# A transformer layer on eight cores: row statistics two blocks ahead, no barrier before attention, three half-row buffers

## The chip, the cores and the metric

The kernel runs on the 8 cores of one Trainium2 chip. Every core runs the same program on its own share of the tokens. The metric is the device time of the slowest core, in microseconds.

## The reference

One pre-norm layer: attention with grouped heads, then a gated feed-forward network with FP8 weights.

```python
def _layernorm(x, axis=-1, eps=1e-5):
    m = jnp.mean(x, axis=axis, keepdims=True)
    v = jnp.var(x, axis=axis, keepdims=True)
    return (x - m) / jnp.sqrt(v + eps)

# x: (4, 4096, 2048) f32; H, KVH, DH = 16, 4, 128; I = 6144
# attention, of the normed x
q = _rmsnorm((x @ Wq).reshape(b, s, H, DH), q_gamma)
k = _rmsnorm((x @ Wk).reshape(b, s, KVH, DH), k_gamma)
v = (x @ Wv).reshape(b, s, KVH, DH)
scores = where(causal, q @ k.T * DH ** -0.5, min)      # k, v repeated 4 times
out = (softmax(scores) @ v) @ Wo + x                    # x: the normed x
# feed-forward, of the normed x; weights cast to float8_e4m3
gate = silu((x @ gate_w) * gate_scale)
up = (x @ up_w) * up_scale
y = ((gate * up) @ down_w) * down_scale
# the layer
x = x + attention(_layernorm(x))
x = x + ffn(_layernorm(x))
```

## The kernel before

Two cores share one sequence: each computes keys and values of all 4096 tokens, and queries, attention and feed-forward of half of the rows. Stage one takes x in 32 row blocks of 128 x 2048 through three buffers; VectorE takes a block's statistics and applies them, TensorE transposes the block, VectorE and ScalarE each evacuate half of it, and keys and values follow for every four blocks. A second program block starts when all engines are through with the first: 32 attention slots (two heads, 512 query rows each), whose matmuls are interleaved with fillers: queries, output projection, and, in slots 30 and 31, the transposes of the second norm's half rows. These half rows are read back from DRAM (`x1d`) by ScalarE's DMA queue into two buffers. The feed-forward runs in two halves of 1024 tokens: 24 gate and up slices, then 24 down blocks; their weights come in by GpSimd's queue, which converts them to FP8 on the way. The semaphore waits of each engine's program set the order.

Of the kernel before, what the change touches and what calls it, by code (L numbers as in the profile page):

```python
# [34 lines left out]
def slot_keys(g):  # L35
    return n_keys(g // 8)
# [150 lines left out]
def _build():  # L187
# [126 lines left out]

    with nc.Block() as blk:  # L315
# [17 lines left out]

        @blk.gpsimd
        def _(pool):
            pool.dma_start(out=ident[:, :], in_=idm).then_inc(cast_in, 16)
# [14 lines left out]

        @blk.tensor
        def _(pe):
            def transposes(n):
# [67 lines left out]
        @blk.vector  # L422
        def _(dve):
            dve.memset(ones[:, :], 1.0)
            dve.memset(eps5[:, :], 1e-5)
            dve.memset(eps8[:, :], 1e-8).then_inc(d_const, 1)

            def stats(n):
                dve.wait_ge(x_in[n % 3], 16 * (n // 3 + 1))
                if n:  # L430
                    dve.wait_ge(d_stat, n)
                for j in range(4):
                    dve.bn_stats(bnp[:, 6 * j:6 * j + 6], xrow[n % 3][:, j * 512:(j + 1) * 512]).then_inc(d_bn, 1)
                r = 4 * tile_of(n // 4) + n % 4
                dve.wait_ge(d_bn, 4 * n + 4)
                dve.bn_aggr(mv[:, 2 * r:2 * r + 2], bnp[:, :]).then_inc(d_stat, 1)

            def apply(n):
                r = 4 * tile_of(n // 4) + n % 4
                dve.wait_ge(a_rstd, n + 1)  # L440
                if n >= 2:
                    dve.wait_ge(t_tp, n - 1)
                dve.tensor_scalar(xn[n % 2][:, :], xrow[n % 3][:, :], mv[:, 2 * r:2 * r + 1], rstd[:, r:r + 1],
                                  ALU.subtract, ALU.mult).then_inc(d_apply, 1)

            def evacuate(n):
                u, i = divmod(n, 4)
                dve.wait_ge(t_tp, n + 1)
                if u >= 3:
                    dve.wait_ge(t_v, 4 * (u - 2))  # L450
                if u in (4, 6):
                    dve.wait_ge(xs_out[0 if u == 4 else 1], 16)
                dst = XT[u % 3][:, :].rearrange("p (dc t) -> p dc t", dc=DC)
                dve.tensor_copy(dst[:, 0:8, i * 128:(i + 1) * 128], blocks8(tpA)).then_inc(d_evac, 1)

            def khat_of(u, kvh):
                c = KVH * u + kvh
                dve.wait_ge(a_kr, c + 1)
                t = tile_of(u)
                dve.scalar_tensor_tensor(khat[:, kvh * S + t * 512:kvh * S + (t + 1) * 512], KVB[kvh], gg[:, 0:1],  # L460
                                         krs[c % 2][:, :], ALU.mult, ALU.mult).then_inc(d_khat, 1)

            stats(0)
            for n in range(4):
                apply(n)
                stats(n + 1)
                if n == 0:
                    dve.wait_ge(const_in, 96)
                    dve.tensor_tensor(gg[:, :], gq[:, :], gk[:, :], ALU.mult)
                    dve.tensor_tensor(gqB[:, :], gqB[:, :], gkB[:, :], ALU.mult).then_inc(d_gam, 1)  # L470
                    dve.wait_ge(d_gam, 1)
                    dve.tensor_reduce(gmax[:, :], gqB[:, :], AX.X, ALU.max, apply_absolute_value=True).then_inc(d_gam, 1)
                    dve.wait_ge(d_gam, 2)
                    dve.tensor_scalar(biasC[:, :], gmax[:, :], -(128.0 ** 0.5), C_OFF, ALU.mult, ALU.add).then_inc(d_gam, 1)
                    dve.wait_ge(d_gam, 3)
                evacuate(n)
            for u in range(NT):
                n = 4 * u + 4
                ahead = u + 1 < NT
                if ahead:  # L480
                    apply(n)
                    stats(n + 1)
                    evacuate(n)
                khat_of(u, 0)
                if ahead:
                    apply(n + 1)
                    stats(n + 2)
                    evacuate(n + 1)
                khat_of(u, 1)
                if ahead:  # L490
                    apply(n + 2)
                    stats(n + 3)
                    evacuate(n + 2)
                khat_of(u, 2)
                if ahead:
                    apply(n + 3)
                    if u + 2 < NT:
                        stats(n + 4)
                khat_of(u, 3)
                if ahead:  # L500
                    evacuate(n + 3)
            dve.tensor_scalar(ra[:, :], rstd[:, :], 1.0, None, ALU.add)
            dve.tensor_tensor(rb[:, :], mv[:, :].rearrange("p (r two) -> p r two", two=2)[:, :, 0], rstd[:, :], ALU.mult)

        @blk.scalar
        def _(act):
            def std(n):
                r = 4 * tile_of(n // 4) + n % 4
                act.wait_ge(d_stat, n + 1)
                if n == 0:  # L510
                    act.wait_ge(d_const, 1)
                act.activation(out=lnv[:, r:r + 1], in_=mv[:, 2 * r + 1:2 * r + 2], func=AF.Ln,
                               bias=eps5[:, 0:1], scale=1.0).then_inc(a_ln, 1)
                act.wait_ge(a_ln, n + 1)
                act.activation(out=rstd[:, r:r + 1], in_=lnv[:, r:r + 1], func=AF.Exp, scale=-0.5).then_inc(a_rstd, 1)

            def evacuate(n):
                u, i = divmod(n, 4)
                act.wait_ge(t_tp, n + 1)
                if u >= 3:  # L520
                    act.wait_ge(t_v, 4 * (u - 2))
                if u in (4, 6):
                    act.wait_ge(xs_out[0 if u == 4 else 1], 16)
                dst = XT[u % 3][:, :].rearrange("p (dc t) -> p dc t", dc=DC)
                act.activation(out=dst[:, 8:16, i * 128:(i + 1) * 128], in_=blocks8(tpB), func=AF.Copy).then_inc(a_evac, 1)

            def square(u, kvh):
                c = KVH * u + kvh
                act.wait_ge(t_k, c + 1)
                if c >= 2:  # L530
                    act.wait_ge(t_ks, c - 1)
                act.activation(out=ksq[c % 2][:, :], in_=KVB[kvh], func=AF.Square).then_inc(a_sq, 1)

            def key_std(u, kvh):
                c = KVH * u + kvh
                act.wait_ge(t_ks, c + 1)
                act.activation(out=KSB[c % 2], in_=KSB[c % 2], func=AF.Ln, bias=eps8[:, 0:1], scale=1.0 / 128).then_inc(a_kl, 1)
                act.wait_ge(a_kl, c + 1)
                if c >= 2:
                    act.wait_ge(d_khat, c - 1)  # L540
                act.activation(out=krs[c % 2][:, :], in_=KSB[c % 2], func=AF.Exp, scale=-0.5).then_inc(a_kr, 1)

            def value(u, j):
                kb = 4 * tile_of(u) + j
                act.wait_ge(t_v, 4 * u + j + 1)
                act.activation(out=vtok[:, kb * 512:(kb + 1) * 512], in_=KVB[j], func=AF.Copy).then_inc(a_v, 1)

            std(0)
            for n in range(4):
                std(n + 1)  # L550
                evacuate(n)
            for u in range(NT):
                n = 4 * u + 4
                ahead = u + 1 < NT
                square(u, 0)
                if ahead:
                    std(n + 1)
                square(u, 1)
                key_std(u, 0)
                if ahead:  # L560
                    evacuate(n)
                square(u, 2)
                if ahead:
                    std(n + 2)
                key_std(u, 1)
                if ahead:
                    evacuate(n + 1)
                square(u, 3)
# [772 lines left out]
```

## Time and profile before

| | before |
|---|---|
| timed runs, median of 3 | 3755.69 us (3416.09 to 4004.83) |
| profiled execution | 3387.84 us |
| its span, slowest core | 3386.3 us (cores: 3359.6 to 3386.3) |
| TensorE matmul busy | 3254.3 us (96%) |
| VectorE busy | 1147.8 us (34%) |
| ScalarE busy | 1005.5 us (30%) |
| GpSimd busy | 353.3 us (10%) |
| mean granted TensorE clock, by core | 0.990 to 0.994 |

The span counts from the first to the last instruction of the core. TensorE is busy for nearly all of it, so what matters are the stretches in which it waits, and what ends each wait.

### The profile page before, as it was taken

Reading aid. Unit: us, or ns where it says so; the run is one execution under the profiler, and the core shown is the slowest. Engines: PE = TensorE matmul, PEld = TensorE weight load, DVE = VectorE, ACT = ScalarE, POOL = GpSimd, SP = SyncE. Lnnn points to the kernel's source line nnn. Section 1 sums busy time; section 2 is a strip of 40 time slices with the busy share of each in tenths; the row PEclk is TensorE's granted clock in tenths of the full one; section 3 lists DMA queues with packets and bytes.
Section 4 is the critical chain, followed back from the end, with each engine's and each line's share of the span. In section 5 each row is a group of like instructions: output and inputs, shape, how many; then the busy total and the mean of one; then the engine's idle time right before and its main releaser. Section 6 shows DMA issues by size and latency. Waiting matters only on the chain.

```text
span 3386.3 us, 44182 instructions; the slowest of 8 cores (3359.6 to 3386.3 us)
## 1 busy us (share of the span) xinstructions
PE 3254.3 (96%) x15808; PEld 1501.4 (44%) x15808; DVE 1147.8 (34%) x1833; ACT 1005.5 (30%) x1195; POOL 353.3 (10%) x286
## 2 busy tenths in 40 slices
PE   5998999999999988999999999989999999999999
PEld 2444444444444433444444444434444444444444
DVE  5562777777777763111211110101211111110111
ACT  2442777788888872000001000000000100010000
POOL 1000012211111101111111000000000000000000
PEclk9999999999999998999999999999999999999999
DMA  9443756622222155567656664895566666654664
GB/s 221 141 154 73 151 146 174 176 88 88 102 86 75 63 103 87 73 57 100 95 49 53 75 44 57 95 100 82 73 39 39 38 38 38 44 38 43 100 96 76
DMA packets 334500, 293.66 MB, mean 87 GB/s; under 512 B 206288, under 2 KB 284496, under 8 KB 321360
## 3 DMA queue, kind: packets, MB, share of 16 engines
q0 software_dynamic: 284320, 146.98, 42.8%
q1 hardware_dynamic: 45360, 127.08, 11.6%
q10 hardware_dynamic: 4608, 16.78, 1.8%
q8 instruction: 133, 2.18, 0.3%
q14 instruction: 79, 0.65, 0.1%
HBM read 483.90 MB, written 54.53 MB: 159 GB/s over the span
## 4 chain that ended last, share of the span: by engine, by line
PE 82%; issue 2%; ACT 2%; DMA 2%; DVE 2%; DVEq 0%; ACTq 0%; POOLq 0%
PE psS L990 20%; PE psS L996 20%; PE psS L1022 9%; PE psS L918 6%; PE psAV L934 6%; PE psF L847 6%; PE psF L864 5%; PE psF L1022 5%; PE psAV L1022 5%; ACT pr L1218 1%; DMA dbuf<-dw 1%; DMA yrow<-x1d 1%; PE psF L878 0%; DVE pr L1073 0%; DVE av L1095 0%
## 5 line engine op out<-in xcount | busy, mean ns | idle before, releaser
L990 PE MATMUL psS<-yT,gbuf 128*128 128x512 bf16 x3072 | 696.5, 380 | 1.0 <-DVE yT L1127 1.0
L996 PE MATMUL psS<-yT,ubuf 128*128 128x512 bf16 x3072 | 694.4, 379 | 0.0
L1218 ACT ACTIVATE pr<-psS,biasC 128x1024 bf16<-128x1024 f32 (+3 forms) x640 | 622.9, 985 | 181.8 <-PE psS L918 161.1
L1281 ACT ACTIVATE gact<-psS,gs_sb 128x512 bf16<-128x512 f32 x192 | 131.9, 687 | 1589.1 <-PE psS L990 1589.1
L990 PEld LDWEIGHTS psS<-yT,gbuf 128*128 128x128 fp8e4 x3072 | 300.7, 98 | 363.2 <-issue 4.0
L996 PEld LDWEIGHTS psS<-yT,ubuf 128*128 128x128 fp8e4 x3072 | 300.6, 98 | 362.4
L1089 DVE TENSOR_TENSOR acc<-acc,pr 128x1024 bf16<-128x1024 bf16 (+3 forms) x544 | 331.0, 608 | 118.8 <-ACT pr L1218 69.1
L918 PE MATMUL psS<-qh,khat 128*128 128x512 bf16 (+3 forms) x1280 | 341.5, 348 | 17.1 <-ACT pr L1218 12.2
L1169 DVE SCALAR_TENSOR_TENSOR fuse_lo<-psS,us_sb,gact 128x512 bf16<-128x512 f32 x128 | 96.1, 751 | 770.8 <-PE psS L996 770.8
L934 PE MATMUL psAV<-pr,vtok 128*128 128x512 bf16 (+3 forms) x1280 | 342.0, 349 | 12.7 <-DVE pr L1073 7.7
L864 PE MATMUL psF<-wos,at 128*128 128x512 bf16 x1024 | 266.8, 379 | 0.0
L847 PE MATMUL psF<-xnT,wqs 128*128 128x512 bf16 x960 | 257.6, 382 | 7.6 <-PEq L315 7.6
L1022 PE MATMUL psS<-dbuf,fuse_lo 128*128 128x512 fp8e4 x1024 | 228.9, 382 | 14.2 <-DMA dbuf<-dw 11.8
L1194 DVE TENSOR_TENSOR ot<-psS,dsB 128x512 f32<-128x512 f32 x32 | 22.1, 691 | 553.8 <-PE psS L1022 553.5
L934 PEld LDWEIGHTS psAV<-pr,vtok 128*128 128x128 bf16 x1280 | 121.7, 98 | 157.6 <-issue 26.8
L918 PEld LDWEIGHTS psS<-qh,khat 128*128 128x128 bf16 x1280 | 116.2, 98 | 155.9 <-issue 68.0
L774 POOL DMA_DIRECT2D gbuf<-gw x48 | 55.7, 1161 | 1187.4 <-PE psS L996 1133.1
L1169 DVE SCALAR_TENSOR_TENSOR fuse_hi<-psS,us_sb,gact 128x512 bf16<-128x512 f32 x64 | 48.0, 751 | 387.0 <-PE psS L996 387.0
L766 POOL TENSOR_SCALAR pc<-pc,ra,rb 128x512 f32<-128x512 f32 x64 | 150.0, 2347 | 161.4 <-DMA pc<-x 160.1
L1022 PEld LDWEIGHTS psS<-dbuf,fuse_lo 128*128 128x128 bf16 x1024 | 100.6, 98 | 137.9 <-issue 19.2
L864 PEld LDWEIGHTS psF<-wos,at 128*128 128x128 bf16 x1024 | 98.6, 98 | 109.2 <-issue 0.2
L847 PEld LDWEIGHTS psF<-xnT,wqs 128*128 128x128 bf16 x960 | 92.7, 98 | 107.2 <-issue 12.5
(95 smaller groups left out, 2316.2 us busy)
## 6 DMA issues: line engine op xcount, KB each, us to landing
xrow<-x SPq DMA_DIRECT2D x32, 1024.0 KB, 7.4
wqs<-wqd POOLq DMA_DIRECT2D x24, 1024.0 KB, 5.2
wos<-wod POOLq DMA_DIRECT2D x24, 1024.0 KB, 8.0
gbuf<-gw POOLq DMA_DIRECT2D x48, 512.0 KB, 10.2
ubuf<-uw POOLq DMA_DIRECT2D x48, 512.0 KB, 16.7
dbuf<-dw POOLq DMA_DIRECT2D x48, 512.0 KB, 10.4
pc<-x SPq DMA_DIRECT2D x64, 256.0 KB, 3.6
x1d<-pc SPq DMA_DIRECT2D x64, 256.0 KB, 2.4
```

Source lines behind the costliest of these rows:

```text
L766: pool.tensor_scalar(pc[p][:, :], pc[p][:, :], ra[:, r:r + 1], rb[:, r:r + 1], ALU.mult, ALU.subtract).then_inc(p_res, 1)
L847: mm = pe.matmul(psF[f % 2][:, :], wq_slice(g)[:, dc * 256 + hd * 128:dc * 256 + (hd + 1) * 128], XT[X_BUF[qc]][:, dc * 512:(dc + 1) * 512 ...
L864: mm = pe.matmul(psF[f % 2][:, :], at[chunk % 2][:, h * 512 + tok * 128:h * 512 + (tok + 1) * 128], wos[h // 8][:, (h % 8) * 512:(h % 8 + ...
L918: mm = pe.matmul(psS[e % 2][:, hd * 512 + c0:(hd + 1) * 512], khat[:, (hg // 2) * S + kb * 128:(hg // 2) * S + (kb + 1) * 128], qh[g % 3][ ...
L934: mm = pe.matmul(psAV[:, hd * 512 + c0:(hd + 1) * 512], vtok[:, kb * 512 + (hg // 2) * 128:kb * 512 + (hg // 2 + 1) * 128], pr[n % 4][:, h ...
L990: mm = pe.matmul(GB[n % 2], gbuf[w].bitcast(FP8)[:, dc * 256 + sub * 128:dc * 256 + (sub + 1) * 128], yT[2 * hf + tc2][:, dc * 512:(dc + 1 ...
L996: mm = pe.matmul(UB[n % 2], ubuf[w].bitcast(FP8)[:, dc * 256 + sub * 128:dc * 256 + (sub + 1) * 128], yT[2 * hf + tc2][:, dc * 512:(dc + 1 ...
L1022: mm = pe.matmul(bank[tb], fuse(i)[:, tb * 128:(tb + 1) * 128], dbuf[sl % 3].bitcast(FP8)[:, k * 512:(k + 1) * 512], start=ic == 0 and k = ...
L1089: dve.tensor_tensor(a, a, p, ALU.add).then_inc(d_sum, 1)
L1169: dve.scalar_tensor_tensor(fuse(icg)[:, tc2 * 512:(tc2 + 1) * 512], UB[n % 2], us_sb[:, icg:icg + 1], gact[n % 2][:, :], ALU.mult, ALU.mul ...
L1218: act.activation(out=pair(pr[n % 4][:, :])[:, :, c0:512], in_=pair(psS[e % 2][:, :])[:, :, c0:512], func=AF.Exp, bias=biasC[:, 0:1], scale ...
L1281: act.activation(out=gact[n % 2][:, :], in_=GB[n % 2], func=AF.Silu, scale=gs_sb[:, icg:icg + 1]).then_inc(a_silu, 1)
```

## The change

- Stage one: statistics are taken two row blocks ahead of the block that is applied, on VectorE, and the standard deviations likewise on ScalarE.
- The two program blocks are merged; the parts of the second follow those of the first on each engine, with waits for what they need. TensorE's first query waits for the last key sums to be read, and its first query sums for the last keys and values.
- The second norm has a third half-row buffer; loads and applies stand at other steps of slots 30 and 31, and fillers of slot 30 end later (`fill_done`).
- The gate and up loads of the second half's first two slices are issued one by one among the down blocks (after 8, 11, 14, 17) rather than as pairs (after 12, 16). The second gate and up pair of the first half waits for 15 applied half rows.

```diff
@@ fill_done
-    last = slot_keys(g) - (9 if g >= 30 else 2)
+    last = slot_keys(g) - (9 if g == 31 else 2)
@@ apply_step
-        return 30 + k // 6, fill_end(30 + k // 6, 2 + k % 6) - 3
-    return 31, 24 + k - 12
+        return 30 + k // 6, fill_end(30 + k // 6, 2 + k % 6) - min(7, k + 4)
+    return 31, 23 + 2 * (k - 12)
+def yrow_no(k):
+
+    return (k % 3, 16 * (k // 3 + 1)) if k < 16 else (k % 2, (96, 80)[k % 2] + 16 * ((k - 16) // 2 + 1))
+def yrow_free(k):
+
+    return k - 2 if k < 16 else max(k - 1, 16)
@@ buffers
-    yrow = [sb(f"yrow{i}", 1024, F32, (186 + 4 * i) * KB) for i in range(2)]
+    yrow = [sb(f"yrow{i}", 1024, F32, at_kb * KB) for i, at_kb in enumerate((186, 190, 168))]
...
@@ gpsimd
+            pool.wait_ge(t_v, 4 * NT)
             load_wo(0)
...
             pool.wait_ge(t_ring, score_entry(31, 31) + 1)
+            pool.wait_ge(d_apply2, 15)
             gate_up(0, 1)
...
                 for n in range(3, 24):
                     down(hf, n)
-                    if hf == 0 and n in (12, 16):
-                        gate_up(1, (n - 12) // 4)
+                    if hf == 0 and n in (8, 14):
+                        gate(1, (n - 8) // 6)
+                    if hf == 0 and n in (11, 17):
+                        up(1, (n - 11) // 6)
@@ tensor
+                if g == 0:
+
+                    pe.wait_ge(a_kr, KVH * NT)
...
             fill(q1, 16)
+
+            pe.wait_ge(d_khat, KVH * NT)
+            pe.wait_ge(a_v, 4 * NT)
             query_sums(0)
@@ vector, stage one
             stats(0)
+            stats(1)
             for n in range(4):
                 apply(n)
-                stats(n + 1)
+                stats(n + 2)
...
             for u in range(NT):
-                n = 4 * u + 4
-                ahead = u + 1 < NT
-                if ahead:
-                    apply(n)
-                    stats(n + 1)
-                    evacuate(n)
-                khat_of(u, 0)
...
+                for i in range(4):
+                    n = 4 * u + 4 + i
+                    if n < 4 * NT:
+                        apply(n)
+                    if n + 2 < 4 * NT:
+                        stats(n + 2)
+                    if i < 3 and n < 4 * NT:
+                        evacuate(n)
+                    khat_of(u, i)
+                if n < 4 * NT:
+                    evacuate(n)
@@ scalar, stage one
             std(0)
+            std(1)
             for n in range(4):
-                std(n + 1)
+                std(n + 2)
                 evacuate(n)
...
@@ scalar, load_row
                 if k == 0:
-                    act.wait_ge(t_fill, q_no(30) + 2)
+                    act.wait_ge(t_fill, q_no(31) + 2)
+                if k == 2:
+
+                    act.wait_ge(d_qh, NSLOT)
...
-                if k >= 2:
-                    act.wait_ge(d_apply2, k - 1)
-                act.dma_start(out=yrow[k % 2][:, :], in_=x1d[b * 128:(b + 1) * 128, h * 1024:(h + 1) * 1024]).then_inc(yr_in[k % 2], 16)
+                row = yrow_no(k)[0]
+                if k >= 3:
+                    act.wait_ge(d_apply2, yrow_free(k))
+                act.dma_start(out=yrow[row][:, :], in_=x1d[b * 128:(b + 1) * 128, h * 1024:(h + 1) * 1024]).then_inc(yr_in[row], 16)
...
+                    if (g, it) == (30, Q_STAT + 3):
+                        load_row(2)
+                    for k2 in range(3, 16):
+                        if apply_step(k2 - 3) == (g, it - 1):
                             load_row(k2)
```

## Rows read from the trace of the kernel before

**Rows 1.** Waits of TensorE over the span: releaser, us in total, times, longest us.
```profile
PE psS L363 <- DVE xn L443: 49.6, 11, 24.5
PE psF L878 <- DVE yn L1119: 16.3, 5, 9.5
...
PE psS L1022 <- DMA dbuf<-dw: 11.8, 1, 11.8
...
PE psF L847 <- PEq L315: 7.6, 1, 7.6
PE psF L878 <- DVE yT L1127: 3.0, 1, 3.0
```

**Rows 2.** The chain that ended last, its longest pieces: start us, us, what.
```profile
1212.31 13.76 DMA yrow<-x1d
1262.73 9.92 DMA yrow<-x1d
...
2192.66 38.38 DMA dbuf<-dw
```

**Rows 3.** DMA issues, page part 6: count, KB each, median us to landing.
```profile
xrow<-x SPq DMA_DIRECT2D x32, 1024.0 KB, 7.4
```

More of the change, by code:

```diff
@@ L313, in tile_of @@
         return NT - 1 - u
+    at = [sb("at0", DC * 512, BF16, 64 * KB), sb("at1", DC * 512, BF16, 112 * KB)]
+    wos = [sb(f"wos{i}", 8 * 512, BF16, (128 + 8 * i) * KB) for i in range(2)]
+    pr = [sb(f"pr{i}", 1024, BF16, (144 + 2 * i) * KB) for i in range(4)]
+    acc = [sb(f"acc{i}", 1024, BF16, (152 + 2 * i) * KB) for i in range(2)]
+    av = sb("av", 1024, F32, 156 * KB)
+    qraw = sb("qraw", 1024, F32, 160 * KB)
+    qsq = sb("qsq", 1024, BF16, 164 * KB)
+    qr = sb("qr", 1024, F32, 168 * KB)
@@ new lines, in _build @@
+    qh = [sb(f"qh{i}", 1024, BF16, at_kb * KB) for i, at_kb in enumerate((172, 174, 166))]
+    rl = sb("rl", 1024, F32, 176 * KB)
+    pc = [sb(f"pc{i}", 512, F32, (180 + 2 * i) * KB) for i in range(3)]
+    yrow = [sb(f"yrow{i}", 1024, F32, at_kb * KB) for i, at_kb in enumerate((186, 190, 168))]
+    yn = [sb(f"yn{i}", 1024, BF16, (194 + 2 * i) * KB) for i in range(4)]
+    yT = [sb(f"yT{i}", DC * 512, BF16, at_kb * KB) for i, at_kb in enumerate((80, 96, 64, 144))]
+    gbuf = [sb(f"gbuf{i}", DC * 256, U8, (160 + 8 * i) * KB) for i in range(2)]
@@ new lines, in _build @@
+    ubuf = [sb(f"ubuf{i}", DC * 256, U8, (164 + 8 * i) * KB) for i in range(2)]
+    fuse_lo = sb("fuse_lo", 32 * 1024, BF16, 0)
+    fuse_hi = sb("fuse_hi", 16 * 1024, BF16, 112 * KB)
+    gact = [sb(f"gact{i}", 512, BF16, (198 + i) * KB) for i in range(2)]
+    dbuf = [sb(f"dbuf{i}", 8 * 512, U8, (186 + 4 * i) * KB) for i in range(3)]
+    dsB = sb("dsB", D, F32, 80 * KB)
+    oc = [sb(f"oc{i}", 512, F32, (88 + 2 * i) * KB) for i in range(6)]
+    ot = [sb(f"ot{i}", 512, F32, (100 + 2 * i) * KB) for i in range(4)]
@@ new lines, in _build, with fuse @@
+    GB = bank[0:2]
+    UB = bank[2:4]
+    def fuse(i):
+        return fuse_lo[:, i * 1024:(i + 1) * 1024] if i < 32 else fuse_hi[:, (i - 32) * 1024:(i - 31) * 1024]
+    xr_in = [semaphore(f"xr_in{i}") for i in range(2)]
+    wo_in = [semaphore(f"wo_in{i}") for i in range(2)]
+    pc_in = [semaphore(f"pc_in{i}") for i in range(3)]
+    yr_in = [semaphore(f"yr_in{i}") for i in range(3)]
+    p_res = semaphore("p_res")
+    wq_out = [semaphore(f"wq_out{i}") for i in range(2)]
+    wq4_out = semaphore("wq4_out")
@@ new lines, in _build @@
+    wo_out = [semaphore(f"wo_out{i}") for i in range(2)]
+    t_fill = semaphore("t_fill")
+    t_ring = semaphore("t_ring")
+    t_av = semaphore("t_av")
+    a_ring = semaphore("a_ring")
+    a_log = semaphore("a_log")
+    a_ln2 = semaphore("a_ln2")
+    a_rstd2 = semaphore("a_rstd2")
+    d_fill = semaphore("d_fill")
+    d_qsq = semaphore("d_qsq")
+    d_qh = semaphore("d_qh")
+    d_mask = semaphore("d_mask")
+    d_sum = semaphore("d_sum")
+    d_av = semaphore("d_av")
+    d_at = semaphore("d_at")
@@ new lines, in _build, with piece @@
+    d_bn2 = semaphore("d_bn2")
+    d_mv2 = semaphore("d_mv2")
+    d_apply2 = semaphore("d_apply2")
+    def piece(w):
+        chunk, k = divmod(w, 16)
+        return 4 * chunk + k % 4, k // 4, w % 3
+    oc_in = [semaphore(f"oc_in{i}") for i in range(6)]
+    ds_in = semaphore("ds_in")
+    dw_in = [semaphore(f"dw_in{i}") for i in range(3)]
+    out_done = [semaphore(f"out_done{i}") for i in range(4)]
+    t_g = semaphore("t_g")
+    t_u = semaphore("t_u")
+    t_dn = semaphore("t_dn")
+    t_dws = semaphore("t_dws")
@@ L315, in _build, with out_at @@
+    a_silu = semaphore("a_silu")
+    d_fuse = semaphore("d_fuse")
+    d_mul = semaphore("d_mul")
+    d_out = semaphore("d_out")
+    def out_at(y):
+        hf, q = divmod(y, 32)
+        fc, tb = divmod(q, 8)
+        return 8 * hf + tb, fc
     with nc.Block() as blk:
@@ L332, in _, with store @@
                     sp.dma_start(out=xnd[1 if n == 12 else 0], in_=XT[(n // 4 - 2) % 3][:, :]).then_inc(xs_out[n // 20], 16)
+            def store(w):
+                ob, cb, p = piece(w)
+                sp.wait_ge(d_fill, wo_no(w) + 1)
+                sp.dma_start(out=x1d[ob * 128:(ob + 1) * 128, cb * 512:(cb + 1) * 512], in_=pc[p][:, :]).then_inc(x1_out[p], 16)
+            for g in range(8):
+                if g in (2, 3):
+                    sp.wait_ge(wq4_in[g - 2], 16)
+                    sp.dma_start(out=wqd[g], in_=wq_slice(g)[:, :]).then_inc(wq4_out, 16)
+                else:
+                    sp.wait_ge(wq_in[g % 2], 16 if g < 2 else 16 * (g // 2))
+                    sp.dma_start(out=wqd[g], in_=wq_slice(g)[:, :]).then_inc(wq_out[g % 2], 16)
@@ new lines, in _ @@
+            for w in range(64):
+                if w in (0, 16):
+                    i = w // 16
+                    sp.wait_ge(t_fill, q_no(8 * i + 7) + 2)
+                    sp.wait_ge(xs_out[1 - i], 16)
+                    sp.dma_start(out=XT[1 + i][:, :], in_=xnd[i]).then_inc(xr_in[i], 16)
+                ob, cb, p = piece(w)
+                if w >= 3:
+                    sp.wait_ge(x1_out[p], 16 * (w // 3))
+                    sp.wait_ge(d_bn2, w - 2)
+                r = own_row(ob)
+                sp.dma_start(out=pc[p][:, :], in_=x[r * 128:(r + 1) * 128, cb * 512:(cb + 1) * 512]).then_inc(pc_in[p], 16)
+                if w < 16 and w % 4 == 1:
+                    for h in range(2):
+                        sp.wait_ge(wo_in[h], 16 * (w // 4 + 1))
+                        sp.dma_start(out=wod[w // 4, h], in_=wos[h][:, :]).then_inc(wo_out[h], 16)
+                if w >= 2:
+                    store(w - 2)
@@ new lines, in _, with final @@
+            store(62)
+            store(63)
+            def final(y):
+                ob, fc = out_at(y)
+                sp.wait_ge(d_out, y + 1)
+                sp.dma_start(out=out[ob * 128:(ob + 1) * 128, fc * 512:(fc + 1) * 512], in_=ot[y % 4][:, :]).then_inc(out_done[y % 4], 16)
+            for p in range(3):
+                sp.wait_ge(x1_out[p], 16 * ((63 - p) // 3 + 1))
+            sp.wait_ge(t_u, 2 * NICG)
+            sp.dma_start(out=dsB[:, :], in_=dsc.broadcast_to([128, D])).then_inc(ds_in, 16)
@@ L334, in _ @@
+            for y in range(64):
+                ob, fc = out_at(y)
+                if y >= 6:
+                    sp.wait_ge(d_out, y - 5)
+                sp.dma_start(out=oc[y % 6][:, :], in_=x1d[ob * 128:(ob + 1) * 128, fc * 512:(fc + 1) * 512]).then_inc(oc_in[y % 6], 16)
+                if y >= 4:
+                    final(y - 4)
+            for y in range(60, 64):
+                final(y)
+            for i in range(4):
+                sp.wait_ge(out_done[i], 16 * 16)
         @blk.gpsimd
@@ new lines, in load_wo @@
+            def load_wo(cb):
+                if cb:
+                    pool.wait_ge(t_fill, wo_no(4 * cb - 1) + 1)
+                c = cb % 4
+                for h in range(2):
+                    if cb < 4:
+                        if cb:
+                            pool.wait_ge(wo_out[h], 16 * cb)
+                        pool.dma_start(out=wos[h][:, :],
+                                       in_=wo[h * 1024:(h + 1) * 1024, c * 512:(c + 1) * 512].rearrange("(hd p) f -> p hd f", p=128)
+                                       ).then_inc(wo_in[h], 16)
+                    else:
+                        if cb == 4:
+                            pool.wait_ge(wo_out[h], 64)
+                        pool.dma_start(out=wos[h][:, :], in_=wod[c, h]).then_inc(wo_in[h], 16)
@@ new lines, in residual, with gate @@
+            def residual(w):
+                ob, cb, p = piece(w)
+                r = own_row(ob)
+                if w == 0:
+                    pool.wait_ge(d_gam, 5)
+                pool.wait_ge(pc_in[p], 16 * (w // 3 + 1))
+                pool.tensor_scalar(pc[p][:, :], pc[p][:, :], ra[:, r:r + 1], rb[:, r:r + 1],
+                                   ALU.mult, ALU.subtract).then_inc(p_res, 1)
+            def gate(hf, ich):
+                c = hf * ICH + ich
+                if c >= 2:
+                    pool.wait_ge(t_u, 4 * (c - 1))
+                pool.dma_start(out=gbuf[ich % 2].bitcast(FP8)[:, :],
+                               in_=gw[:, ich * 256:(ich + 1) * 256].rearrange("(dc p) f -> p dc f", p=128)
+                               ).then_inc(gu_in[ich % 2], 16)
@@ new lines, in up, with gate_up, down @@
+            def up(hf, ich):
+                c = hf * ICH + ich
+                if c >= 2:
+                    pool.wait_ge(t_u, 4 * (c - 1))
+                pool.dma_start(out=ubuf[ich % 2].bitcast(FP8)[:, :],
+                               in_=uw[:, ich * 256:(ich + 1) * 256].rearrange("(dc p) f -> p dc f", p=128)
+                               ).then_inc(gu_in[ich % 2], 16)
+            def gate_up(hf, ich):
+                gate(hf, ich)
+                up(hf, ich)
+            def down(hf, n):
+                sl = 24 * hf + n
+                fc, ic = divmod(n, 6)
+                if sl < 3:
+                    pool.wait_ge(t_fill, tp_no(31) + 1)
+                else:
+                    fc3, ic3 = divmod(sl - 3, 6)
+                    if ic3 == 5:
+                        pool.wait_ge(t_dn, 8 * fc3 + 8)
+                    else:
+                        pool.wait_ge(t_dws, 5 * fc3 + ic3 + 1)
+                pool.dma_start(out=dbuf[sl % 3].bitcast(FP8)[:, :],
+                               in_=dw[ic * 1024:(ic + 1) * 1024, fc * 512:(fc + 1) * 512].rearrange("(k p) f -> p k f", p=128)
+                               ).then_inc(dw_in[sl % 3], 16)
@@ new lines, in _ @@
+            pool.wait_ge(t_v, 4 * NT)
+            load_wo(0)
+            load_wq(4)
+            load_wq(5)
+            for g in range(3, NSLOT):
+                if g + 3 < NSLOT:
+                    load_wq(g + 3)
+                if g >= 8:
+                    residual(2 * g - 16)
+                    residual(2 * g - 15)
+                    if g % 2:
+                        load_wo((g - 7) // 2)
+                if g == 30:
+                    pool.wait_ge(d_qh, NSLOT)
+                    pool.wait_ge(t_ring, score_entry(29, 31) + 1)
+                    gate_up(0, 0)
@@ new lines, in _ @@
+            pool.wait_ge(t_ring, score_entry(31, 31) + 1)
+            pool.wait_ge(d_apply2, 15)
+            gate_up(0, 1)
+            for hf in range(2):
+                for ich in range(2, ICH):
+                    if hf == 0 and ich < 18:
+                        residual(46 + ich)
+                        if ich in (5, 9, 13):
+                            load_wo(12 + (ich - 1) // 4)
+                    gate_up(hf, ich)
+                    if ich >= ICH - 3:
+                        down(hf, ich - (ICH - 3))
+                for n in range(3, 24):
+                    down(hf, n)
+                    if hf == 0 and n in (8, 14):
+                        gate(1, (n - 8) // 6)
+                    if hf == 0 and n in (11, 17):
+                        up(1, (n - 11) // 6)
@@ L505, in _ @@
[L505 to L549, printed above, removed]
-                std(n + 1)
[L551 to L568, printed above, removed]
-                if ahead:
-                    std(n + 3)
-                key_std(u, 2)
-                if ahead:
-                    evacuate(n + 2)
-                value(u, 0)
-                key_std(u, 3)
-                if u + 2 < NT:
-                    std(n + 4)
-                value(u, 1)
-                if ahead:
-                    evacuate(n + 3)
-                value(u, 2)
-                value(u, 3)
@@ L1031, in _, with stats @@
         def _(dve):
+            dve.memset(ones[:, :], 1.0)
+            dve.memset(eps5[:, :], 1e-5)
+            dve.memset(eps8[:, :], 1e-8).then_inc(d_const, 1)
+            def stats(n):
+                dve.wait_ge(x_in[n % 3], 16 * (n // 3 + 1))
+                if n:
+                    dve.wait_ge(d_stat, n)
+                for j in range(4):
+                    dve.bn_stats(bnp[:, 6 * j:6 * j + 6], xrow[n % 3][:, j * 512:(j + 1) * 512]).then_inc(d_bn, 1)
+                r = 4 * tile_of(n // 4) + n % 4
+                dve.wait_ge(d_bn, 4 * n + 4)
+                dve.bn_aggr(mv[:, 2 * r:2 * r + 2], bnp[:, :]).then_inc(d_stat, 1)
@@ new lines, in apply, with evacuate @@
+            def apply(n):
+                r = 4 * tile_of(n // 4) + n % 4
+                dve.wait_ge(a_rstd, n + 1)
+                if n >= 2:
+                    dve.wait_ge(t_tp, n - 1)
+                dve.tensor_scalar(xn[n % 2][:, :], xrow[n % 3][:, :], mv[:, 2 * r:2 * r + 1], rstd[:, r:r + 1],
+                                  ALU.subtract, ALU.mult).then_inc(d_apply, 1)
+            def evacuate(n):
+                u, i = divmod(n, 4)
+                dve.wait_ge(t_tp, n + 1)
+                if u >= 3:
+                    dve.wait_ge(t_v, 4 * (u - 2))
+                if u in (4, 6):
+                    dve.wait_ge(xs_out[0 if u == 4 else 1], 16)
+                dst = XT[u % 3][:, :].rearrange("p (dc t) -> p dc t", dc=DC)
+                dve.tensor_copy(dst[:, 0:8, i * 128:(i + 1) * 128], blocks8(tpA)).then_inc(d_evac, 1)
@@ new lines, in khat_of @@
+            def khat_of(u, kvh):
+                c = KVH * u + kvh
+                dve.wait_ge(a_kr, c + 1)
+                t = tile_of(u)
+                dve.scalar_tensor_tensor(khat[:, kvh * S + t * 512:kvh * S + (t + 1) * 512], KVB[kvh], gg[:, 0:1],
+                                         krs[c % 2][:, :], ALU.mult, ALU.mult).then_inc(d_khat, 1)
+            stats(0)
+            stats(1)
+            for n in range(4):
+                apply(n)
+                stats(n + 2)
+                if n == 0:
+                    dve.wait_ge(const_in, 96)
+                    dve.tensor_tensor(gg[:, :], gq[:, :], gk[:, :], ALU.mult)
+                    dve.tensor_tensor(gqB[:, :], gqB[:, :], gkB[:, :], ALU.mult).then_inc(d_gam, 1)
+                    dve.wait_ge(d_gam, 1)
+                    dve.tensor_reduce(gmax[:, :], gqB[:, :], AX.X, ALU.max, apply_absolute_value=True).then_inc(d_gam, 1)
+                    dve.wait_ge(d_gam, 2)
+                    dve.tensor_scalar(biasC[:, :], gmax[:, :], -(128.0 ** 0.5), C_OFF, ALU.mult, ALU.add).then_inc(d_gam, 1)
+                    dve.wait_ge(d_gam, 3)
+                evacuate(n)
@@ new lines, in _ @@
+            for u in range(NT):
+                for i in range(4):
+                    n = 4 * u + 4 + i
+                    if n < 4 * NT:
+                        apply(n)
+                    if n + 2 < 4 * NT:
[4 more added lines that the diff above has]
+                if n < 4 * NT:
+                    evacuate(n)
+            dve.wait_ge(d_stat, 4 * NT)
+            dve.wait_ge(d_apply, 4 * NT)
@@ L1032, in fill_out @@
+            dve.tensor_scalar(ra[:, :], rstd[:, :], 1.0, None, ALU.add).then_inc(d_gam, 1)
+            dve.tensor_tensor(rb[:, :], mv[:, :].rearrange("p (r two) -> p r two", two=2)[:, :, 0], rstd[:, :], ALU.mult).then_inc(d_gam, 1)
             def fill_out(g, j):
@@ L1113, in second_apply @@
                 b, h = divmod(k, 2)
-                dve.wait_ge(yr_in[k % 2], 16 * (k // 2 + 1))
+                row, n = yrow_no(k)
+                dve.wait_ge(yr_in[row], n)
                 dve.wait_ge(a_rstd2, 1 if b < 8 else b // 4)
@@ new lines, in evacuate, with square @@
+            def evacuate(n):
+                u, i = divmod(n, 4)
+                act.wait_ge(t_tp, n + 1)
+                if u >= 3:
+                    act.wait_ge(t_v, 4 * (u - 2))
+                if u in (4, 6):
+                    act.wait_ge(xs_out[0 if u == 4 else 1], 16)
+                dst = XT[u % 3][:, :].rearrange("p (dc t) -> p dc t", dc=DC)
+                act.activation(out=dst[:, 8:16, i * 128:(i + 1) * 128], in_=blocks8(tpB), func=AF.Copy).then_inc(a_evac, 1)
+            def square(u, kvh):
+                c = KVH * u + kvh
+                act.wait_ge(t_k, c + 1)
+                if c >= 2:
+                    act.wait_ge(t_ks, c - 1)
+                act.activation(out=ksq[c % 2][:, :], in_=KVB[kvh], func=AF.Square).then_inc(a_sq, 1)
@@ new lines, in _ @@
+            std(0)
+            std(1)
+            for n in range(4):
+                std(n + 2)
+                evacuate(n)
+            for u in range(NT):
+                n = 4 * u + 4
+                ahead = u + 1 < NT
+                square(u, 0)
+                if ahead:
+                    std(n + 2)
+                square(u, 1)
+                key_std(u, 0)
+                if ahead:
+                    evacuate(n)
+                square(u, 2)
+                if ahead:
+                    std(n + 3)
+                key_std(u, 1)
+                if ahead:
+                    evacuate(n + 1)
+                square(u, 3)
+                if u + 2 < NT:
+                    std(n + 4)
+                key_std(u, 2)
+                if ahead:
+                    evacuate(n + 2)
+                value(u, 0)
+                key_std(u, 3)
+                if u + 2 < NT:
+                    std(n + 5)
+                value(u, 1)
+                if ahead:
+                    evacuate(n + 3)
+                value(u, 2)
+                value(u, 3)
```

330 lines of the change are left out of this document (42 added, 288 removed).

## The prediction

> TensorE bounds the kernel: it is busy for 3254.3 of the 3386.3 us span, so the change can only win from the remaining 132 us, and only where TensorE itself waits. [rows 1] put 49.6 us on the first norm's rows, 24.5 of them one wait for the first row, which the change keeps; about 25 are left, spread over ten short waits. Taking the row statistics two blocks ahead removes the step to ScalarE and back from these, but only three row buffers exist: the load of row n+2 starts after row n-1 is applied and takes 7.4 us [rows 3], and VectorE now stands at its statistics before it evacuates row n. While the first four rows come in, at some 5 us a row, that is likely to give back part of the gain. I count 8 us saved here.
>
> Without the barrier TensorE goes straight on to the first query: 7.6 us [rows 1], I count 7. The second norm's rows cost 16.3 us of TensorE waits and another 3.0 on what they evacuate [rows 1], behind two transfers of 13.76 and 9.92 us in the chain of waits [rows 2]; a third buffer and earlier steps should hide most: 14. The down weights wait once, 11.8 us [rows 1], behind a 38.38 us transfer [rows 2] that stands in the queue behind a gate and up pair; the new order spreads the pair over the down blocks: 9, with a chance that a smaller wait remains. Nothing is added to TensorE's work. The sum is 8 + 7 + 14 + 9 = 38 us, or 1.1%.
>
> The strongest way to the other side: VectorE, stalled on row loads in every block of the first stage, delays TensorE by 3 us in each of 32 rows, 96 us, which leaves a loss of 96 - 30 = 66 us, 3822 us.
>
> The span of the profiled execution should thus be about 3348 us. The timed runs of the kernel before spread from 3416 to 4005 us with the granted clock; on the footing of their median, 3755.69 - 38 = 3718 us is the likeliest, range 3360 to 3880. Faster by over 2%: 0.10; within 2%: 0.85; slower: 0.05.

## The result, and the profile after

The change makes the kernel a little faster.

| | before | changed |
|---|---|---|
| timed beside each other, first | 3585.89 us median (3406.45 to 4004.83) | 3373.92 us median (3366.55 to 3882.33) |
| ratio, first | | 0.9886, 95% interval 0.985 to 0.9922 |
| timed beside each other, again | 3387.89 us (3384.2 to 3393.87) | 3365.19 us (3363.48 to 3366.75) |
| ratio, again | | 0.9931, 95% interval 0.9917 to 0.9946 |
| profiled execution, us | 3387.84 | 3370.02 |
| spans of the cores | 3359.6 to 3386.3 | 3349.4 to 3368.2 |
| granted clock of the cores | 0.990 to 0.994 | 0.995 to 0.997 |

In some executions the four cores of a die run at a lower mean clock, as in one of the changed kernel (0.843 to 0.849, 3882 us); such dies and executions are in the medians of the first timing and are left out of the ratios and of all that follows. The two ratios just overlap. The second, from 4 executions against 8 that lie within 10 us of each other, is the one I trust: 3387.89 - 3365.19 = 22.7 us.

Waits of TensorE over the span, changed kernel, core 1, its slowest (releaser, us in total, times, longest us), to be held against [rows 1], which are of core 3, the slowest of the kernel before:

```profile
PE psS L635 <- DVE xn L922: 56.4, 13, 26.2
PE psS L785 <- ACT pr L1246: 23.2, 35, 7.1
PE psAV L801 <- DVE pr L1017: 8.0, 18, 0.8
PE psS L647 <- ACT xnT L1165: 7.2, 1, 7.2
PE psAV L665 <- DVE khat L939: 5.1, 2, 3.2
PE psS L813 <- DVE acc L1033: 4.3, 1, 4.3
PE psF L745 <- DVE yT L1072: 2.9, 1, 2.9
```

Three of the waits are gone: the barrier's (7.6 us), the down block's (11.8) and that on applied half rows (16.3). The wait on evacuated half rows stays (3.0, now 2.9). But the wait on applied rows of stage one has grown from 49.6 to 56.4 us, with 7.2 more for an evacuation, and scores wait 23.2 us for exponentials where they waited 12.2 (18.2 to 23.2 over the cores, before 12.1 to 12.6).

The first of these, the growth in stage one, is read in the timeline. Changed kernel, core 1, 17 to 66 us (start us, us, engine, line; in brackets the idle time before and what ended it):

```profile
21.89 2.47 DVE L912 BATCH_NORM_STATS2 bnp<-xrow 128x6 f32<-128x512 f32 x4 [1.05 <-DMA xrow<-x]
...
24.64 1.28 DVE L922 TENSOR_SCALAR xn<-xrow,mv,rstd 128x2048 bf16<-128x2048 f32 x1
...
35.71 2.47 DVE L912 BATCH_NORM_STATS2 bnp<-xrow 128x6 f32<-128x512 f32 x4 [4.06 <-DMA xrow<-x]
...
40.70 1.87 PE L635 MATMUL psS<-ident,xn 128*128 128x128 bf16 x16 [6.83 <-DVE xn L922]
...
50.74 2.47 DVE L912 BATCH_NORM_STATS2 bnp<-xrow 128x6 f32<-128x512 f32 x4 [4.70 <-DMA xrow<-x]
...
55.46 8.82 PE L647 MATMUL psS<-xnT,wk_sb 128*128 128x512 bf16 x32 [7.19 <-ACT xnT L1165]
```

In the kernel before, core 3, TensorE waited less than half as long for the third group of transposes:

```profile
35.27 1.86 PE L363 MATMUL psS<-ident,xn 128*128 128x128 bf16 x16 [3.09 <-DVE xn L443]
```

and VectorE waited for no row but the first (its waits from 0 to 65 us):

```profile
DVE bnp L433 <- DMA xrow<-x: 16.6, 1, 16.6
```

The chain of waits of the stretch from 17 to 66 us in the changed kernel (start us, us, what):

```profile
24.64 1.29 DVE xn L922
...
26.00 9.55 DMA xrow<-x
...
35.71 2.48 DVE bnp L912 x4
...
39.01 1.34 DVE xn L922
...
40.41 10.17 DMA xrow<-x
...
50.74 2.48 DVE bnp L912 x4
```

The load of row 3 starts at 26.00, when row 0 has been applied, and the statistics of row 3 now stand in VectorE's program right behind the second apply, ahead of an evacuation. VectorE idles 4.06 us for it, and TensorE idles 6.83 us before the transposes of row 2, which VectorE applies only behind these statistics. The same happens with row 5. The load times of 9.55 and 10.17 us, against the median of 6.9 over the 32 rows of this run, are those of a stretch in which the DMA engines are full:

```profile
24.00:45.00 21.00, 5.59 (x48) 4.88 (x48) 15.08 (x28) 3.88 (x11) 0.00 (x0) 1.00 1.12 215
```

(changed kernel, core 1, windows: from and to, us, then busy us of PE, PEld, DVE, ACT, POOL, the granted clock, the DMA share and GB/s; the share is 1.12.) The kernel before was no better off there: the share from 24 to 45 us is 1.08 on its core 3, and the row loads issued in the first 70 us take 10.2 us by the median on the slowest core of either kernel.

By stage, from the starts of the first and last matmul of each line, as means over the eight cores of a profiled execution:

| stretch, us | before | changed | changed, profiled again |
|---|---|---|---|
| start to first transposes | 23.7 | 25.1 | 25.9 |
| to the first key matmul | 20.5 | 29.2 | 28.7 |
| to the last value matmul | 273.4 | 278.3 | 277.6 |
| to the first query matmul | 5.9 | 0.2 | 0.2 |
| to the first gate matmul | 981.3 | 965.5 | 965.2 |
| to the first down matmul | 728.7 | 728.8 | 728.7 |
| to the last down matmul | 1334.5 | 1327.3 | 1327.3 |
| sum: start to the last down matmul | 3368.0 | 3354.4 | 3353.5 |

So stage one lost 1.4 + 8.7 + 4.9 = 15.0 us (the first 1.4 since the statistics of row 1, at 21.89 us above, now stand ahead of the first apply), and the rest won 5.7 + 15.8 + 7.2 = 28.7. The 4.9 us behind the first key matmul lie mostly on cores 0, 1 and 6, which lost 8.4 to 8.8 us each: TensorE waits 3.0 to 5.1 us there for scaled keys (`khat`), for which it did not wait before, and its granted clock falls more often. On core 0 it is 0.83 to 0.85 in four windows of 10 us between 76 and 266 us, where the kernel before has two windows with 0.87 and 0.83. The last 7.2 are a mean of four cores that won 12 to 15 us and four that won at most 1.

### The profile page after: what moved, and what is told of

Same layout as the page of the kernel before. It is cut to its first block, busy times and chain, and to the rows that moved or that the text cites. A ratio compares the mean times of both kernels' runs of the same rounds, so it can differ in the third digit from the quotient of the medians.

```text
span 3368.2 us, 44226 instructions; the slowest of 8 cores (3349.4 to 3368.2 us)
## 1 busy us (share of the span) xinstructions
PE 3248.6 (96%) x15808; PEld 1500.1 (45%) x15808; DVE 1147.9 (34%) x1833; ACT 1004.0 (30%) x1194; POOL 352.2 (10%) x286
## 4 chain that ended last, share of the span: by engine, by line
PE 88%; DVE 3%; DMA 3%; ACT 3%; issue 3%; DVEq 0%; ACTq 0%; SPq 0%
PE psS L860 20%; PE psS L866 20%; PE psS L892 10%; PE psS L785 6%; PE psAV L801 6%; PE psF L714 6%; PE psF L731 5%; PE psF L892 5%; PE psAV L892 5%; DMA xrow<-x 2%; PE psS L647 2%; PE psAV L665 1%; ACT pr L1246 1%; PE psS L665 1%; DMA yrow<-x1d 1%
## 5 line engine op out<-in xcount | busy, mean ns | idle before, releaser
L785 PE MATMUL psS<-qh,khat 128*128 128x512 bf16 (+3 forms) x1280 | 341.1, 348 | 26.8 <-ACT pr L1246 23.2
L801 PEld LDWEIGHTS psAV<-pr,vtok 128*128 128x128 bf16 x1280 | 121.5, 98 | 152.3 <-issue 22.7
## 6 DMA issues: line engine op xcount, KB each, us to landing
gbuf<-gw POOLq DMA_DIRECT2D x48, 512.0 KB, 12.2
```

The source lines that it names most:

```text
L785: mm = pe.matmul(psS[e % 2][:, hd * 512 + c0:(hd + 1) * 512], khat[:, (hg // 2) * S + kb * 128:(hg // 2) * S + (kb + 1) * 128], qh[g % 3][ ...
L801: mm = pe.matmul(psAV[:, hd * 512 + c0:(hd + 1) * 512], vtok[:, kb * 512 + (hg // 2) * 128:kb * 512 + (hg // 2 + 1) * 128], pr[n % 4][:, h ...
```

## The experiments

All are the changed kernel with one edit. Four ran on one chip, the last two (one of them the changed kernel itself) on another, each time beside the kernel before. That kernel took 3386.2 us by the median on the one chip and 3387.9 on the other, so times from the two can be compared to some 2 us.

**Statistics one block ahead again.**

```diff
             stats(0)
-            stats(1)
             for n in range(4):
                 apply(n)
-                stats(n + 2)
+                stats(n + 1)
...
-                    if n + 2 < 4 * NT:
-                        stats(n + 2)
+                    if n + 1 < 4 * NT:
+                        stats(n + 1)
```

and the same on ScalarE (`std`). Expected:

> The changed kernel with row statistics and standard deviations one block ahead again, as before; all else as changed. Main theory: two ahead costs time at the start, because VectorE stands at the statistics of a row whose load began only when the block before was applied. Then the first key matmul comes at about 45 us (53.0 to 55.5 us in the changed kernel, 41.8 to 45.3 before), the last value matmul starts 8 to 18 us earlier than the changed kernel's 328.0 to 337.1 us, the waits of TensorE on applied rows after 64 us stay near 15 us, and the kernel takes about 3361 us in the profile, 9 us less than the changed one's 3370. Rival: the late first key matmul has another cause (rows that come in late by chance), and two ahead saves waits later. Then the first key matmul stays near 53 us or the waits after 64 us grow by 5 us or more, and the kernel takes 3375 us or more.

Measured: first key matmul at 42.1 to 46.0 us (before 41.8 to 45.9), the last value matmul at 317.4 in the mean of the cores (332.6 changed, 317.6 before), the kernel 3351.61 us in one execution, 18 us under the changed one's 3370.02, where 9 were expected. That is one execution. Die by die there is more: the slowest core of a die took 3348.1 to 3350.3 us in this kernel (five dies, median 3349.8) and 3360.8 to 3376.0 us in the changed one (fifteen, median 3362.9), so the look-ahead costs 13 us of span, beside 15.2 us by the start of the last value matmul. After 64 us TensorE waits on applied rows for 12.4 to 14.6 us over the cores of this kernel, as in the kernel before, and for 15.0 to 18.6 in the changed one, so looking ahead saved nothing there. Waits of TensorE from 64 to 340 us, first this kernel, core 5:

```profile
PE psS L635 <- DVE xn L922: 14.6, 7, 2.3
```

then the changed kernel, core 1:

```profile
PE psS L635 <- DVE xn L922: 15.6, 9, 2.3
```

and VectorE's waits from 0 to 65 us, this kernel, core 5, where only the first row is waited for:

```profile
DVE bnp L912 <- DMA xrow<-x: 16.8, 1, 16.8
DVE xnT L933 <- PE psS L635: 7.6, 1, 7.6
DVE xn L922 <- ACT rstd L1154: 3.1, 4, 2.1
```

and the same view of the changed kernel, core 1:

```profile
DVE bnp L912 <- DMA xrow<-x: 27.5, 5, 16.7
```

27.5 - 16.7 = 10.8 us of new waits for rows, to be rid of 3.1 us of waits for ScalarE. The kernel before had the same 3.1 us, on each of its eight cores.

**Two more row buffers, statistics still two ahead.** Blocks 3 and 4 have buffers of their own in the place of the third transposed tile, which is not written until block 8.

```diff
+    xrow += [sb(f"xrow{i}", D, F32, (96 + 8 * (i - 3)) * KB) for i in (3, 4)]
...
-                if n >= 3:
-                    sp.wait_ge(d_apply, n - 2)
+                if n >= 5:
+                    sp.wait_ge(d_apply, n - 4 if n < 8 else n - 2)
```

> The changed kernel with two more row buffers for blocks 3 and 4 (in the place of the third transposed tile, free until block 8), so that the loads of blocks 3 and 4 are issued at the start and those of 5 to 7 one or two blocks earlier; statistics stay two ahead. Theory of latency: VectorE's 4.1 and 4.7 us waits for rows 3 and 5 come from loads issued too late, 9.6 and 10.2 us before they land. Then they go, the first key matmul comes at about 45 to 48 us instead of 53.0 to 55.5, and the kernel takes some 7 us less than the changed one. Rival, bandwidth: the DMA engines are busy all the time from 24 to 65 us (share 1.1), so rows asked for earlier only share it, the first row lands later, and the first key matmul stays at 52 us or later.

Measured: first key matmul at 42.7 to 46.3 us, last value matmul at 320.1 in the mean, 3356.0 us by the median (3354.3 to 3357.1), some 9 us less than the changed kernel on the other chip where 7 were expected, ratio to before 0.9904 (0.9875 to 0.9933). The loss of the start is gone with the look-ahead kept, so it was loads issued too late and not the look-ahead as such, nor bandwidth alone. The loads themselves got no faster: those issued in the first 70 us took 13.3 us by the median (core 7; 10.2 in the changed kernel), but were under way early enough. Of the chain of this kernel up to 41 us, core 7, only the first row is left as a load:

```profile
4.33 18.16 DMA xrow<-x
...
26.60 2.48 DVE bnp L920 x4
...
32.33 2.48 DVE bnp L920 x4
...
36.87 2.48 DVE bnp L920 x4
```

After 64 us, with three buffers again, VectorE still waits for rows there, where the kernel with statistics one ahead shows no such wait; this may be the 2.7 us between 320.1 and 317.4, which no run settles:

```profile
DVE bnp L920 <- DMA xrow<-x: 10.5, 6, 4.6
```

**Gate and up loads of the second half as pairs again.**

```diff
-                    if hf == 0 and n in (8, 14):
-                        gate(1, (n - 8) // 6)
-                    if hf == 0 and n in (11, 17):
-                        up(1, (n - 11) // 6)
+                    if hf == 0 and n in (12, 16):
+                        gate_up(1, (n - 12) // 4)
```

> The changed kernel with the gate and up loads of the second half issued as pairs after down blocks 12 and 16 again. Theory: the spread loads took away the single wait of 9.4 to 11.8 us that cores 0, 3, 4 and 7 had for a down block; then it comes back on some cores with a granted clock under 1 beside it, and the slowest core's span grows by 6 to 15 us over the changed kernel's 3368. Rival: with the rest of the change the queue stands otherwise and the wait does not come back; then the span stays within 4 us, and the gain lies elsewhere.

Measured: the wait is back on cores 1, 3, 4 and 6 with 8.4 to 13.9 us, and the slowest span is 3376.1 us (changed: 3368.2); 3378.1 us by the median, ratio to before 0.9976 (0.9963 to 0.9988). Its chain, core 1:

```profile
2181.02 3.47 PE psF L890 x16
2185.33 35.52 DMA dbuf<-dw
2220.98 9.74 PE psS L890 x32
```

The cores hit are partly others than before (0, 3, 4, 7), but the slowest core is again one that waits. From the first to the last down matmul these four take 1338.5 to 1342.8 us and the others 1327.3 to 1328.6.

**The second norm's part undone** (two half-row buffers, the old steps and filler pace, no wait for 15 applied half rows).

```diff
-        return 30 + k // 6, fill_end(30 + k // 6, 2 + k % 6) - min(7, k + 4)
-    return 31, 23 + 2 * (k - 12)
+        return 30 + k // 6, fill_end(30 + k // 6, 2 + k % 6) - 3
+    return 31, 24 + k - 12
...
-    return (k % 3, 16 * (k // 3 + 1)) if k < 16 else (k % 2, (96, 80)[k % 2] + 16 * ((k - 16) // 2 + 1))
+    return k % 2, 16 * (k // 2 + 1)
...
```

> The changed kernel with the whole part on the second norm undone: two half-row buffers, the old steps of loads and applies, the old filler pace of slot 30, no wait for 15 applied half rows. Theory: this part is the largest gain; from the first query to the first gate matmul the changed kernel takes 959.6 to 969.9 us and the one before 980.4 to 984.9. Then TensorE's waits on applied half rows come back at 12 to 17 us, that stretch grows by 11 to 24 us, and the kernel takes some 3385 us. Rival: the waits only moved to the scores behind them (waits on the exponentials grew from 12.2 to between 18.2 and 23.2 us), and the gain came from the rest; then undoing it costs under 5 us.

Measured: first query to first gate matmul 979.0 us in the mean (965.5 changed, 981.3 before), 3376.6 us by the median (3374.45 to 3389.44) where some 3385 were expected, ratio to before 0.9972 (0.9954 to 0.999). The profiled execution took 3380.16 us. Both the theory and its rival are borne out in part. Waits of TensorE over the span, this kernel, core 3:

```profile
PE psF L744 <- DVE yn L1063: 22.3, 7, 8.7
PE psS L784 <- ACT pr L1245: 12.0, 32, 1.0
```

22.3 us are back (12.2 to 22.3 over the cores, before 12.1 to 16.6) and 23.2 - 12.0 = 11.2 leave: about half of what the part removes only moves, and 13.5 us of the stretch are won.

**The changed kernel once more.**

> The changed kernel as it is, timed beside the kernel before on one chip. Theory: the profiled executions tell the size of the change, 3370 against 3388 us, so the ratio here is about 0.995, and the ratio of 0.989 measured first holds something of the 3406 and 3416 us that the kernel before took then. The stages by the mean of the cores stay as in the first profile: first transposes to first key matmul 29 us, first query to first gate matmul 966 us, down stages and second half 1327 us. Rival: the ratio of 0.989 is that of the change, and shows again.

Measured: ratio 0.9931 (0.9917 to 0.9946), the stages as in the table above. The theory holds in its direction and not in its size: the gain is smaller than the first ratio says, and with 0.7% still larger than the 0.5% expected.

**The barrier put back** (the program cut in two blocks ahead of `query`, `load_wq`, `store`, `fill_out` and `query_std`).

```diff
+    with nc.Block() as blk:
...
             def query(g):
```

> The changed kernel with the program cut in two blocks again ahead of attention, so that all engines meet there; all else as changed. Theory: the barrier costs what the trace shows, 6 us in the mean of the cores between the last value matmul and the first query (3.5 to 7.7 us before, 0.2 changed), and nothing further; the kernel then takes about 6 us more than the changed one on this chip, a ratio to it of 1.002. Rival: the engines behind the barrier also start late (GpSimd's weight loads, ScalarE's and VectorE's programs), and the stretch from the first query to the first gate matmul grows by 3 us or more on top; then 10 us or more.

Measured: 4.9 us between the last value and the first query matmul, 966.5 us from there to the first gate matmul (965.2), 3371.1 us (3370.2 to 3377.3) against 3365.19 (3363.5 to 3366.8) on the same chip: 5.9 us. Nothing of size follows behind the barrier. Its wait in this kernel, core 0:

```profile
PE psF L874 <- PEq L407: 4.5, 1, 4.5
```

## Why the prediction was right and wrong

The change has four parts, and the kernel gained 22.7 us of 3387.89 (0.7%) where both were timed on one chip. Two parts of about equal size are the main cause of the gain: the second norm's half rows, loaded and applied earlier with a third buffer, and the second half's gate and up loads, issued one by one. With the second norm's half rows as before (two buffers, late steps) the kernel took 3376.6 us instead of 3365.2, the ratio to the kernel before rose from 0.9931 to 0.9972, and the stretch from the first query to the first gate matmul from 965.5 to 979.0 us. With the second half's gate and up loads issued as pairs again it took 3378.1 us, the ratio rose to 0.9976, and four cores waited 8.4 to 13.9 us for a down block. The missing barrier gives 5.9 us. Taking the row statistics two blocks ahead costs 13 to 15 us, and without that loss the change would have brought more: with statistics one block ahead again the last value matmul starts at 317.4 us instead of 332.6, and the kernel took 3351.61 us (one execution). Against the median of the kernel before on the same chip, each kernel without one part won 9.6 us (second norm), 8.0 (single loads) and 34.6 (look-ahead), where the whole change wins 22.7; so the parts are worth about 13, 15 and -12 us, with 6 for the barrier 22 in all. Two steps of the prediction failed: the gain of the look-ahead, and the median from which the time was counted.

**Stage one: the first step that failed.** The prediction said that taking the row statistics two blocks ahead "removes the step to ScalarE and back" from some 25 us of waits, and that the start gives back only part: 8 us saved. It saved nothing and cost 15.0. The prediction had the mechanism of the loss in hand (three row buffers, a load that begins when row n-1 is applied, VectorE standing at statistics before it evacuates) and gave it too small a size. It took 7.4 us for the load, the median over 32; the loads on the chain of the start took 9.55 and 10.17, in a stretch in which the DMA share is 1.12. That could have been read beforehand: in the kernel before, the row loads issued in the first 70 us took 10.2 us by the median, with a share of 1.08 from 24 to 45 us. With two more row buffers and the look-ahead kept, the first key matmul comes at 42.7 to 46.3 us instead of 53.0 to 55.5. The Trainium skill, in "DMA: Bandwidth & Descriptors", section "Rules for kernel authors", has this as a rule: issue the DMA early, compute, wait on its semaphore late. This case agrees, by these 9 to 10 us: where the reading alone is moved ahead, the wait comes earlier and the load does not.

The other half of the error is the gain. VectorE waited for ScalarE's standard deviation for 3.1 us in all, in four waits, in the first 65 us of the kernel before as of the one with statistics one ahead again. TensorE's waits on applied rows after 64 us are 14.6 us with one block ahead and 15.6 with two. "TensorE waits for the apply" was read as "the apply waits for ScalarE's standard deviation", without looking one step further back. These 14.6 us are seven waits of 2.0 to 2.3 us, and the kernel before shows what stands ahead of each (core 3, the first of them):

```profile
63.00 0.75 DVE L460 SCALAR_TENSOR_TENSOR khat<-psS,gg,krs 128x512 bf16<-128x512 f32 x1 [1.79 <-ACT krs L541]
63.67 1.34 DVE L443 TENSOR_SCALAR xn<-xrow,mv,rstd 128x2048 bf16<-128x2048 f32 x1
...
65.37 1.46 PE L363 MATMUL psS<-ident,xn 128*128 128x128 bf16 x16 [2.16 <-DVE xn L443]
```

The apply stands behind a product of keys in VectorE's program, and VectorE waits 1.4 to 1.8 us there for ScalarE's scale of the keys (`krs`). The change doesn't touch that order; whether another one would save these waits, no run tests.

**The strongest way to the other side** put the same stall at 3 us in each of 32 rows, 96 us. VectorE does wait for rows that way, but five times in the first 65 us, the first row included, and seven times after that (14.0 us; changed kernel, core 1). Two thirds of the 15.0 us are lost before the first key matmul (1.4 + 8.7), the rest behind it: the mechanism is real, and its cost a sixth of the 96 us.

**The barrier: right.** For going straight on to the first query 7 us were predicted; it is 5.7 by the stages, and 5.9 by putting the barrier back.

**The second norm: right in size.** For a third half-row buffer and earlier steps 14 us were predicted; it is 15.8 by the stages, and 13.5 by undoing it. Not foreseen was where the rest went. VectorE still stands at half-row loads, for 5.3 to 12.9 us over the cores where it stood 14.5 to 21.7 (changed kernel, core 1, the chain; start us, us):

```profile
1219.54 13.78 DMA yrow<-x1d
1234.21 0.69 DVE acc L1030
...
1266.48 10.74 DMA yrow<-x1d
1278.18 0.69 DVE acc L1030
```

but the applies now stand early enough that TensorE doesn't wait for them; it waits for exponentials, whose buffers VectorE's late sums hold: 23.2 us instead of 12.2. The longest of these waits is 7.1 us, and ScalarE waits as long for such a sum (changed kernel, core 1, waits of ScalarE from 1150 to 1310 us):

```profile
ACT pr L1246 <- DVE acc L1030: 11.0, 2, 7.1
```

**The down stage: right mechanism, small in size for the core that counts.** For spreading the gate and up loads over the down blocks 9 us were predicted, for an 11.8 us wait; the cores that had it took 1339.4 to 1342.5 us from first to last down matmul, and 1327.3 without it, so 12 to 15 us. The wait costs more than itself, since the granted clock is lower behind it (the last section has the rows). Putting the pairs back alone brought waits of 8.4 to 13.9 us on four cores.

**The sum.** Predicted 8 + 7 + 14 + 9 = 38 us. In the mean of the cores the stages give -15.0 + 5.7 + 15.8 - 0.1 + 7.2 = 13.6; the span of the slowest core went from 3386.3 to 3368.2 us, 18.1 us, and the predicted span was 3348. With the stage-one term right (-15 for +8) the sum would have been 38 - 23 = 15, so that one term explains the missed span.

**The time in microseconds: the second step that failed.** The prediction took 38 us from the median of 3755.69 us and called 3718 the likeliest. The changed kernel's median was 3373.92, 344 us less and near the low end of the range. What failed is the footing: that median was the middle one of three executions spread over 3416 to 4005 us, and such a spread comes and goes (the changed kernel's first four executions reach 3882 us, its next four lie between 3363 and 3367). The footing that held was the span of the profiled execution. The first ratio, 0.9886, agrees with the predicted 1.1%, but by luck: the two fastest executions of the kernel before took 3406 and 3416 us there, while the eight beside which the ratio was 0.9931 took 3384 to 3394.

## What to carry to other kernels

Working further ahead in an engine that takes its program in order needs the loads moved ahead too, here by two more buffers: if the load of item n+2 can only start when item n-1 is done, statistics of n+2 placed right behind item n put the load time on the path. Take that load time from the stretch in question and not from the whole kernel (10.2 us here, not 7.4). Before moving work ahead to hide a step, look at what the engine itself waited for; 3.1 us of waits can't pay for 15. And a load that stood behind a pair of others in one queue was mended here by spreading the pair: that took away a wait that only some cores had, and these were the slowest.

## What the runs showed of the hardware

A single wait of TensorE costs more than its length. Windows of the kernel before, core 3, around the late down block (from and to, us; busy us of PE, PEld, DVE, ACT and POOL with the number of instructions; the granted clock; the DMA share; GB/s):

```profile
2210.00:2220.00 10.00, 9.43 (x44) 4.10 (x42) 2.77 (x4) 0.00 (x0) 0.03 (x1) 1.00 1.09 178
2220.00:2230.00 10.00, 0.00 (x0) 0.00 (x0) 0.00 (x0) 0.00 (x0) 0.85 (x1) 0.65 1.16 174
2230.00:2240.00 10.00, 8.82 (x29) 3.45 (x30) 0.00 (x0) 0.00 (x0) 0.00 (x0) 0.66 0.61 45
2240.00:2250.00 10.00, 10.00 (x48) 4.55 (x47) 0.00 (x0) 0.00 (x0) 1.58 (x2) 1.00 0.03 2
```

and of the changed kernel, core 1, where nothing waits:

```profile
2220.00:2230.00 10.00, 10.00 (x48) 4.51 (x46) 0.00 (x0) 0.00 (x0) 0.00 (x0) 1.00 1.14 76
2230.00:2240.00 10.00, 10.00 (x48) 4.56 (x47) 0.00 (x0) 0.00 (x0) 0.87 (x1) 1.00 1.06 81
```

TensorE did nothing from 2220 to 2230; behind it the granted clock is 0.66, a mix of its two levels of 2.4 and 1.2 GHz, and 29 matmuls are done in a window that holds 48. The first 32 matmuls after such a wait take 8.6 to 10.0 us instead of 6.91 on the eight cores that have one (four of the kernel before, four of the one with the pairs put back), so 1.7 to 3.1 us on top of the wait. The Trainium skill, in "TensorE: Matmul & The Clock Gate", section "What's actually happening", says that the throttled state is the default and activity releases it. The rows agree: behind the idle stretch the granted clock is 0.66 from 2230 to 2240, and with TensorE at work it is 1.00 from 2240 to 2250. The higher mean clock of all cores in the changed kernel (0.995 to 0.997, before 0.990 to 0.994) fits with its fewer long waits.

Which core waits for the down block changes from kernel to kernel: cores 0, 3, 4 and 7 in the kernel before, cores 1, 3, 4 and 6 with the pairs put back, while the other four had no wait that the trace lists. In both profiles of the changed kernel no core has one. What picks the cores, no run shows.
